# Self-attention stage: new fixed instruction orders for five engines

**Profile.** One profiled execution on the slowest core, in us unless ns is written; L12 is line 12 of the kernel. 1 busy time (PEld: TensorE's weight loads), 2 busy tenths in 40 slices (PEclk: granted clock), 3 DMA queues, 4 the chain that ended last, 5 costly groups with the idle time before them and its releaser, 6 DMA issues. The chain is left out here.

```text
span 3235.9 us, 77354 instructions
## 1 busy us (share of the span) xinstructions
PE 2841.8 (88%) x21714; PEld 2031.5 (63%) x21714; DVE 2464.0 (76%) x5422; ACT 1715.5 (53%) x3331; POOL 1334.3 (41%) x2306
## 2 busy tenths in 40 slices
PE   4999999999999999985888888888886599899998
PEld 3666666666666666654666666666664244688887
DVE  3778887877787787764788888888786788677776
ACT  2445554545554455443566666666564488444444
POOL 4666666666666666652222222222221244111111
PEclk8999999999999999996888888888887799999999
DMA  6666667766766776635667767776674488555554
GB/s 87 111 114 110 110 111 115 108 110 111 113 111 111 113 110 111 111 61 110 130 132 136 140 135 134 135 142 132 129 137 107 151 304 304 208 195 186 186 186 149
DMA packets 377425, 444.53 MB, mean 137 GB/s; under 512 B 87440, under 2 KB 303632, under 8 KB 377360
## 3 DMA queue, kind: packets, MB, share of 16 engines
q1 hardware_dynamic: 377360, 443.73, 64.5%
HBM read 146.81 MB, written 117.44 MB: 82 GB/s over the span
## 5 line engine op out<-in xcount | busy, mean ns | idle before, releaser
L458 ACT ACTIVATE probs<-bank 128x512 f32<-128x512 f32 (+2 forms) x896 | 488.2, 569 | 413.2 <-PE bank L376 408.1
L503 DVE TENSOR_REDUCE negmax<-bank 128x2 f32<-128x512 f32 (+2 forms) x896 | 553.0, 644 | 154.8 <-PE bank L354 152.5
L1428 PE MATMUL bank_f<-w2q,hq 128*128 128x256 f32 x2048 | 443.7, 380 | 6.8 <-ACT hq L1443 6.8
L1428 PEld LDWEIGHTS bank_f<-w2q,hq 128*128 128x128 f32 x2048 | 390.1, 191 | 60.4 <-ACT hq L1443 7.1
L984 DVE TENSOR_REDUCE negmax<-bank 128x4 f32<-128x480 f32 x512 | 320.2, 647 | 120.7 <-PE bank L800 120.5
L350 PE MATMUL bank<-mask,ident_b 128*128 128x512 bf16 (+2 forms) x896 | 331.5, 370 | 78.5 <-DMA kst<-part2k 53.9
L302 POOL TENSOR_SCALAR_AFFINE_SELECT probs<-probs 124x438 f32<-124x438 f32 (+1 forms) x640 | 347.3, 543 | 78.5
L800 PE MATMUL bank<-kst,qst 96*128 96x120 bf16 x2048 | 213.2, 249 | 149.9 <-DMA qst<-part2q 143.9
L354 PE MATMUL bank<-kst,qst 96*128 96x256 bf16 (+1 forms) x2048 | 332.3, 253 | 0.0
L930 ACT ACTIVATE probs<-bank 120x512 f32<-120x512 f32 x512 | 283.0, 597 | 84.2 <-PE bank L811 83.5
L376 PE MATMUL bank<-qst,kst 99*128 99x256 bf16 (+1 forms) x2048 | 317.0, 254 | 3.8 <-DMA qst<-nmT 3.1
(11 more groups left out here) (170 smaller groups left out, 5438.0 us busy)
## 6 DMA issues: line engine op xcount, KB each, us to landing
hidden_scratch<-hid SPq DMA_DIRECT2D x96, 512.0 KB, 2.7
back<-hidden_scratch SPq DMA_DIRECT2D x96, 512.0 KB, 5.2
x_scratch<-xo SPq DMA_DIRECT2D x128, 256.0 KB, 2.6
qst<-part0q SPq DMA_DIRECT2D x192, 130.0 KB, 3.9
kst<-part0k SPq DMA_DIRECT2D x192, 130.0 KB, 4.4
qst<-part0q SPq DMA_DIRECT2D x192, 128.0 KB, 3.8
xT<-in_xT SPq DMA_DIRECT2D x64, 260.0 KB, 2.8
qst<-part1q SPq DMA_DIRECT2D x128, 130.0 KB, 4.4
```

The source lines that it names most:

```text
L458: nc.scalar.activation(probs[u][:], e_bank[i % 2][:, 0:nh * cols], ACT.Exp, scale=float(dh) ** -0.5).then_inc(probs_ready, 1)
L503: nc.vector.tensor_reduce(negmax[:, t, h0:h0 + nh], s_bank[i % 2][:, 0:nh * cols].rearrange("p (h k) -> p h k", k=cols), AX.X, ALU.max, ne ...
L1428: last = nc.tensor.matmul(banks[2 + c.parity][:, t * d:(t + 1) * d], hq[j % 2][:, i, t * P:(t + 1) * P], w2q[:, 2 * j + i, :], start=(j + ...
```

**Starting point.**

| what | before |
| --- | --- |
| median of three runs | 3242.18 us |
| profiled execution, its own time / span of the trace | 3237.61 / 3235.9 us |
| mean granted TensorE clock | 0.938 of full speed |
| self-attention, steady stretch 700 to 1360 us: PE / DVE / ACT / POOL busy | 629.92 / 526.53 / 335.18 / 415.42 of 660 us |
| the same stretch: granted clock, share of the DMA engines, rate | 1.00, 0.70, 111 GB/s |
| 1500 to 2500 us (cross-attention and on): PE busy, granted clock | 818.64 of 1000 us, 0.87 |
| 2500 to 3236 us: PE busy, granted clock | 669.78 of 736 us, 0.95 |

**Task.**

```python
q = proj(Wq, bq); k = proj(Wk, bk); v = proj(Wv, bv)       # x: (64, 256, 256)
scores = jnp.einsum('bhsd,bhtd->bhst', q, k) * SCALE
mask = (jnp.abs(i - j) <= 32) | (i < 4) | (j < 4)
scores = jnp.where(mask[None, None], scores, -jnp.inf)
attn = jax.nn.softmax(scores, axis=-1)
out = jnp.einsum('bhst,bhtd->bhsd', attn, v)
out = out.transpose(0, 2, 1, 3).reshape(B, S, HIDDEN)
x = _layernorm(x + out @ Wo.T + bo)
# then cross-attention and the feed-forward part, which the change leaves alone
```

**Modification.** The four strings are replaced, and SyncE loads the residual input `xb` before the transposed input `xT` instead of after it. The loop over the two sets of transfers is written out; the second wait on `st_done` drops out there, as the first has the same value. No piece of work is added or removed. On VectorE, `k0` (the rest of the first half of the keys) moves ahead of two `s`, and `k1` moves ahead of `y`; on GpSimd `p3q` (part 2 of the queries) comes after three `m` and not five; on TensorE the first product with the values (`pv`) comes after 11 `s` and 10 `e` instead of 9 and 8, and the last `s` now stands before the third `pv`.

```diff
--- before.py
+++ after.py
@@ -100,10 +100,10 @@
 
 ON_POOL = (0, 1, 2, 3, 4, 5, 6, 8, 10, 11)
 
-SELF_PE = """s q0 s s q1 e s e s e k0 e s e s k1 s s e wo e e pv e s s e e pv s e s pv s e e v nm pv"""
-SELF_ACT = """q0 e e e q1 e e k0 p2q k1 e e e e p2k e e e ln e e nm"""
-SELF_DVE = """s tb s q0 s norm s s q1 s s t2 s s k0 y k1 s s ta s s s xo v"""
-SELF_POOL = """resid m m m m m p3q m m m p3k m m neg"""
+SELF_PE = """s s q0 s q1 e e s s e k0 e s e s k1 s e s wo e e s s e e pv e s pv s e s pv e e v nm pv"""
+SELF_ACT = """q0 e e q1 e k0 e e p2q e k1 e e e p2k e e ln e e e nm"""
+SELF_DVE = """s s tb s q0 norm s s q1 s s t2 k0 s s k1 y s s s s s ta xo v"""
+SELF_POOL = """resid m m m p3q m m m m m p3k m neg m"""
 
 
 def numbered(plan):
@@ -236,22 +236,28 @@
                     sp.dma_start(to, part[i][p][:].rearrange("r b c -> r (b c)")).then_inc(stacked[i][b.slot], 16)
 
             def step(ahead, new, front, attend, end):
+                if attend is not None:
+                    t = attend
+                    lone_wait(sp, ready, n_const, (y_ready, t.count(1, -2)))
+                    sp.dma_start(xb[t.slot][:], x_in[t.n].rearrange("(t p) e -> p t e", p=P)).then_inc(xb_loaded[t.slot], 16)
                 if ahead is not None:
                     a = ahead
                     lone_wait(sp, ready, n_const, (v_done, a.count(1, -2)))
                     sp.dma_start(xT[a.slot][:], xT_in[a.n].rearrange("k p c -> p k c")).then_inc(xT_loaded[a.slot], 16)
-                if attend is not None:
-                    lone_wait(sp, ready, n_const, (y_ready, attend.count(1, -2)))
-                    sp.dma_start(xb[attend.slot][:], x_in[attend.n].rearrange("(t p) e -> p t e", p=P)).then_inc(xb_loaded[attend.slot], 16)
                 if new is not None:
                     b = new
-                    for i in range(2):
-                        lone_wait(sp, ready, n_const, (p1_ready, b.count(4, 2 * i + 2)), (st_done, b.count(units, -2 * units)))
-                        stack(b, i, 0)
-                        lone_wait(sp, ready, n_const, (p2_ready, b.count(2, i + 1)))
-                        stack(b, i, 1)
-                        lone_wait(sp, ready, n_const, (p3_ready, b.count(2, i + 1)))
-                        stack(b, i, 2)
+                    lone_wait(sp, ready, n_const, (p1_ready, b.count(4, 2)), (st_done, b.count(units, -2 * units)))
+                    stack(b, 0, 0)
+                    lone_wait(sp, ready, n_const, (p2_ready, b.count(2, 1)))
+                    stack(b, 0, 1)
+                    lone_wait(sp, ready, n_const, (p3_ready, b.count(2, 1)))
+                    stack(b, 0, 2)
+                    lone_wait(sp, ready, n_const, (p1_ready, b.count(4, 4)))
+                    stack(b, 1, 0)
+                    lone_wait(sp, ready, n_const, (p2_ready, b.count(2, 2)))
+                    stack(b, 1, 1)
+                    lone_wait(sp, ready, n_const, (p3_ready, b.count(2, 2)))
+                    stack(b, 1, 2)
                 if end is not None:
                     o = end
                     lone_wait(sp, ready, n_const, (xo_ready, o.count(2, 2)))
```

**Effect.** New time over old: 0.9849, so faster.

| | before | after |
| --- | --- | --- |
| median, measured side by side | 3240.76 us | 3191.14 us (3187.7 to 3193.59) |
| ratio, 95% interval | 1 | 0.9849 (0.983 to 0.9868) |
| span of the profiled execution | 3235.9 us | 3191.9 us |
| step of the self-attention | 21.72 us | 21.02 us |

Each median is that of four runs. The kernel became 49.6 us faster (3240.76 - 3191.14). The step is the mean distance of the first score units of two steps, between 100 and 1300 us. One operation that runs once a step gives nearly the same: the copy of the transposed maxima on ScalarE, 64 times in either kernel. Its line gives the shortest, median and longest duration in ns, and the first and last start.

The account below looks back on a forecast made before the run. TensorE bounds the self-attention (busy 629.92 of 660 us; step 21.67 us, about 1.0 us idle). Winning 0.5 to 0.6 us in each of some 62 steps, about 34 us, gives 3208 us, range 3185 to 3245 us.

Parts of the forecast that it names:

- TensorE's wait for the last key transfer: At the start of a self-attention step: 0.5 to 0.6 us of the 0.76 us wait goes, about 34 us in all.
- three moves: Self-attention: keys' rest ahead of the statistics, part 2 of the queries two masks earlier, residual load one issue earlier; about 34 us.
- the keys' rest, made late on VectorE: Its second half, computed behind the layer-norm statistics, delays the last key transfer; moving it ahead shortens the chain; no separate size.
- one chain of instructions: Self-attention: keys' rest at 707.08, GpSimd's part 2 at 708.62, last key transfer issued at 709.88, TensorE on at 715.67.
- side effect: Part 2 of the keys, still behind eight masks, gains only some 0.4 us by itself but finds emptier transfer queues.
- part 2 of the queries two masks earlier: On GpSimd in the self-attention: the first key transfers should go out about 1.5 us sooner.
- the residual load one issue earlier: On SyncE: frees GpSimd sooner, which waits 6.2 us a step for this load; no separate gain given.
- denser orders: Self-attention: exponentials wait for the maxima's transfer, or VectorE and GpSimd for one another; step +0.3 us, about 3260 us; slower 0.15.
- The later stages: Stages after the self-attention: they should not move.

**Why the prediction was right in direction and range, and wrong about the cause.**

**The main cause.** ScalarE's new order sends the first of a step's twelve on-chip transfers out 0.74 us sooner, and as these transfers queue one behind another, the last of them, and with it the next step, comes sooner too: some 31 of the 50 us. Part 2 of the queries, moved forward on GpSimd, takes a gap out of the queue and brings some 20 us. Queries and keys are split into three bf16 parts each; twelve transfers copy them into the operands of the score units, six for the queries and then six for the keys, and a step's first score unit waits for the last of them. So in the self-attention of the kernel before a step is a ring of two pieces: from the step's first score unit to the issue of the first query transfer, 5.83 us, and from there to the first score unit of the next step, 15.89 us; together the 21.72 us of the step. The second piece is nearly all transfers: the last one lands 15.65 us after the first was issued. They queue and land one after another. The kernel before, a step whose first query transfer goes out at 700.04 us; the first line gives start and duration of the issue, the next two KB and us from issue to landing, the last one us, then busy us and number of PE, PEld, DVE, ACT, POOL, granted clock, DMA share and GB/s of a stretch:

```profile
705.18 0.55 SPq L236 DMA_DIRECT2D qst<-part2q  x1
...
qst<-part2q SPq DMA_DIRECT2D x1, 130.0 KB, 3.7
kst<-part2k SPq DMA_DIRECT2D x1, 130.0 KB, 5.6
...
709.15:710.65 1.50, 1.50 (x22) 0.99 (x22) 1.30 (x3) 0.77 (x3) 1.37 (x3) 1.00 1.15 122
```

Part 2 of the queries lands at 705.18 + 3.7 = 708.9, the last key transfer, issued at 709.88, at 715.5. The six key transfers land in these 6.6 us, 1.1 us each, which is 130 KB at the 122 GB/s of the stretch. As long as the queue is not empty, the last transfer therefore lands a nearly fixed time after the first one starts: 15.34 to 15.41 us on average in the seven of the eleven kernels in which part 2 of the queries goes out 3.8 to 5.1 us after the first transfer, though the last transfer is issued between 9.8 and 11.2 us after it. In the four others, the kernel before among them, part 2 goes out 5.8 to 6.2 us after the first transfer, and the last landing comes after 15.63 to 15.92 us: SyncE, which issues in order, often waits for part 2 until the engines have little left to move. The kernel before, two steps later, where share and rate fall to 0.22 and 53 GB/s:

```profile
749.36 0.56 SPq L236 DMA_DIRECT2D qst<-part2q  x1
...
749.50:751.00 1.50, 1.50 (x16) 1.03 (x13) 1.44 (x5) 0.87 (x2) 1.24 (x4) 1.00 0.22 53
752.50:754.00 1.50, 1.50 (x26) 0.94 (x23) 1.50 (x3) 0.89 (x3) 1.37 (x3) 1.00 1.15 118
```

So a step gets shorter when the first transfer starts sooner, or when this gap closes. The new order of ScalarE does the first: it makes part 0 of the second query half after two exponentials and not three, and the first query transfer goes out 5.09 us after the first score unit, 0.74 us sooner. With ScalarE's order as before, and with it the place of the negated maxima on GpSimd and SyncE's loop, but every other part of the change in place, the kernel took 3219.92 us and TensorE waited 37.1 us for the last key transfer; the whole change takes 3191.14 us and waits 0.7 us; as ratios to the kernel before beside them, 0.9945 (0.9926 to 0.9964) and 0.9849 (0.983 to 0.9868), a difference of some 31 us. The last transfer is even issued 0.34 us later in the step by the new order (5.09 + 10.98 us after the first score unit, for 5.83 + 9.91). With the residual load in its old place the same three things make the difference between 0.9949 (0.9931 to 0.9968) and 0.9805 (0.9784 to 0.9826). No run takes the three apart. But SyncE's part did not get faster: it issues the first transfer 0.53 or 0.54 us after ScalarE starts that part 0, with either order (721.49 - 720.96 in the kernel before, 723.07 - 722.53 after). And the negated maxima and what was written out in SyncE's loop come behind that issue in the step. ScalarE's order alone, on the kernel before, was not tried.

**That TensorE's wait for the last key transfer would go: right, and more was won than said.** The forecast took 0.5 to 0.6 us of a wait of 0.76 us a step, 34 us in all, and came to 3208 us, with a range of 3185 to 3245 us. Over a longer stretch the wait is 0.70 us a step, and it went, 38.7 to 0.7 us; the step fell from 21.72 to 21.02 us. The term was sized too small. That the step fell by just as much as this wait is chance: TensorE waits more elsewhere (its idle time fell by 0.5 us a step), and with the residual load alone moved the step fell by 0.31 us while this wait rose to 51.3 us. That the time fell in the range is in good part luck too: the forecast named three moves, of which one brought nothing and one costs time among the new orders, and it did not name the order of ScalarE, which brought the most.

**That the keys' rest, made late on VectorE, holds the chain back: wrong.** With nothing but this rest moved ahead of the statistics, the ratio is 1.0002 (0.9991 to 1.0014), and the last transfer goes out no sooner (10.36 us after the first, for 10.31). In the old order ScalarE comes to part 1 of the keys only after its ninth exponential, and the transfers before it still fill the queue. The step of the forecast that failed is to follow one chain of instructions back from the last transfer: here that transfer queues behind eleven others, and it landed 15.34 to 15.41 us after the first one's issue whether its own issue came 9.8 or 11.2 us after it. The forecast saw the queue and priced it as a side effect.

**That part 2 of the queries two masks earlier helps: right, but it is the smaller part.** It closes the gap among the transfers: with it alone put back in the new kernel the second piece of the ring is 16.16 us, TensorE waits 25.0 us for the last key transfer, and the ratio to the kernel before 0.9912 (0.9895 to 0.9929) where the whole change has 0.9849 (0.983 to 0.9868): some 20 us. Moved alone in the kernel before, it sent the first key transfer out 1.3 us sooner (the forecast said about 1.5 us) and brought 0.3%, because the masks behind it came late and TensorE waited for them 52.8 us in 54 steps before the first product with the values; the new order of TensorE makes room for that, and does nothing by itself (1.0000, 0.999 to 1.001).

**That the residual load one issue earlier helps: only in the old orders.** Moved alone it saved 20 us (3213.70 against 3233.75 us beside it), for GpSimd then makes part 2 of the queries 0.7 us sooner after the first transfer and the same gap closes (15.58 us in place of 15.89). In the new kernel it costs about 14 us: with the loads put back in the old order that kernel takes 3176.53 us, a ratio of 0.9805 (0.9784 to 0.9826) where the whole change has 0.9849 (0.983 to 0.9868). Part 2 of the queries closes the gap already, and the earlier residual sum on GpSimd holds up VectorE's normalisation (806 ns for one half, 440 ns with the loads in the old order; last section). That this is what costs the 14 us is argued from the waits below, and no run moves the normalisation alone.

**Where the rest went.** First transfer 0.74 us sooner and no gap (15.89 to about 15.6 us) would make a ring of about 20.7 us. The new kernel with the loads in the old order has it nearly: 20.79 us. The kernel after has 21.02. There the next step's first score unit comes 0.55 us after the last landing, where it is 0.23 us in the kernel before: the transfers mostly no longer come last, and TensorE's own work and its waits for the maxima on VectorE set the step (16.5 us in 40 waits; 1.0 us in 2 waits with the loads in the old order).

**That denser orders could cost time: in part so, and the gain covers it.** The forecast's way to a slower kernel was that the exponentials wait for the transfer of the maxima, or VectorE and GpSimd for one another, at 0.3 us a step. No wait for the transfer of the maxima appeared among TensorE's waits. The other came, with the residual load, and the 0.23 us a step between 20.79 and 21.02 are put down to it. The later stages kept their clock (0.86 against 0.87).

**What to carry to other kernels.**

Where many transfers share the DMA engines and run back to back, price the batch: the time the first one starts, plus the bytes at the rate the trace shows, plus the gaps among them; here moving a late link of the chain was worth nothing, as the batch stayed as long. Look for what releases the first transfer, even if that engine is half idle (here ScalarE, busy for 335 of 660 us, with a small operation behind one exponential too many). When several orders change at once, one may be worth nothing or little alone and more beside another, or help alone and harm beside the rest, as here; so take one out of the whole as well as putting one into the old.

**What the runs showed of the hardware.**

GpSimd's residual sum and VectorE's normalisation, both with two inputs in SBUF, do not run side by side. Groups of the normalisation between 100 and 1300 us (count, busy us, mean ns, idle before), in the kernel after and then in the same kernel with the loads in the old order:

```profile
L526 DVE TENSOR_TENSOR o_norm<-o_turn,rsum 128x256 f32<-128x256 f32 x114 | 87.3, 806 | 1.9
```

```profile
L526 DVE TENSOR_TENSOR o_norm<-o_turn,rsum 128x256 f32<-128x256 f32 x116 | 46.3, 440 | 2.0
```

The kernel before:

```profile
L520 DVE TENSOR_TENSOR o_norm<-o_turn,rsum 128x256 f32<-128x256 f32 x110 | 73.4, 707 | 1.9
```

One step of the kernel after:

```profile
700.46 1.27 POOL L290 TENSOR_TENSOR xb<-xb,b_o 128x512 f32<-128x512 f32 x1 [4.96 <-DMA xb<-in_x]
...
700.72 1.79 DVE L526 TENSOR_TENSOR o_norm<-o_turn,rsum 128x256 f32<-128x256 f32 x2
```

And one of the same kernel with the loads in the old order, where VectorE is first:

```profile
695.87 0.76 DVE L526 TENSOR_TENSOR o_norm<-o_turn,rsum 128x256 f32<-128x256 f32 x2
...
696.39 1.37 POOL L290 TENSOR_TENSOR xb<-xb,b_o 128x512 f32<-128x512 f32 x1 [5.52 <-DMA xb<-in_x]
```

GpSimd ends at 700.46 + 1.27 = 701.73; VectorE, which began at 700.72, is done at 702.51, that is 0.78 us later, the time that both halves take undisturbed (0.76 us). It stood still from its start to the end of GpSimd's instruction. In the other step GpSimd is second; it ends at 696.39 + 1.37 = 697.76, that is 1.13 us after VectorE (695.87 + 0.76 = 696.63), and took 0.10 us longer than the 1.27 us above. The kernel before has these stalls too (707 ns for one half), so they are not new; with part 2 of the queries alone moved early they are gone (441 ns). By the Trainium skill, SBUF — State Buffer, section "SBUF: two separate sides", the two engines share a pair of ports under an exclusive lock, and the one that comes second blocks until the other is done, also where VectorE has two SBUF inputs and GpSimd reads SBUF. The trace agrees, with 806 ns against 440.
